# Five row tiles of the last stage change engine: from GpSimd to ScalarE

**Profiler page.** One profiled execution on the slowest core, in us unless ns is written; L12 is line 12 of the kernel. 1 busy time (PEld: TensorE's weight loads), 2 busy tenths in 40 slices (PEclk: granted clock), 3 DMA queues, 4 the chain that ended last, 5 costly groups with the idle time before them and its releaser, 6 DMA issues.

```text
span 537.4 us, 12107 instructions
## 1 busy us (share of the span) xinstructions
PE 449.6 (84%) x3338; PEld 411.4 (77%) x3338; DVE 313.4 (58%) x1009; ACT 100.3 (19%) x210; POOL 380.0 (71%) x410
## 2 busy tenths in 40 slices
PE   2888988988988988988988988888988988989681
PEld 1888977887987877877887877777777887889670
DVE  7566665555556565565565565566465565455494
ACT  6022022022022022022012112112111111100352
POOL 6777777777777777777777777777777777775301
PEclk9999999988989999999988999999998988999986
DMA  8494333333333333333333333333333333333025
GB/s 246 120 294 152 107 103 103 106 107 101 104 107 105 103 104 107 104 103 106 107 104 102 106 107 102 103 107 107 103 102 107 106 102 104 107 106 88 5 71 169
DMA packets 29544, 60.48 MB, mean 113 GB/s; under 512 B 7552, under 2 KB 17036, under 8 KB 29532
## 3 DMA queue, kind: packets, MB, share of 16 engines
q0 software_dynamic: 18768, 51.23, 32.8%
q1 hardware_dynamic: 10350, 8.90, 5.3%
q10 hardware_dynamic: 414, 0.20, 0.1%
HBM read 57.10 MB, written 3.20 MB: 112 GB/s over the span
## 4 chain that ended last, share of the span: by engine, by line
POOL 40%; issue 24%; PE 22%; DVE 7%; DVEq 3%; ACT 1%; DMA 1%; POOLq 0%; ACTq 0%
POOL rows L284 40%; PE sums L748 11%; PE proj L717 10%; DVEq L561 2%; DVE ring L539 1%; DVE ln_stats L651 1%; ACT z L441 1%; DVE ring L550 1%; DMA rows<-in_x,staged 1%; DVE z L646 1%; DVE ring L552 1%; DVE select L533 1%; DVEq L550 0%; PE proj L736 0%; POOLq L302 0%
## 5 line engine op out<-in xcount | busy, mean ns | idle before, releaser
L284 POOL DMA_INDIRECT rows<-in_x,staged x391 | 371.0, 949 | 121.0 <-issue 115.7
L748 PE MATMUL sums<-select,rows 128*128 128x128 f32 x1564 | 267.6, 296 | 63.0 <-DVE select L533 32.0
L748 PEld LDWEIGHTS sums<-select,rows 128*128 128x128 f32 x1564 | 213.5, 198 | 97.5 <-issue 49.8
L539 DVE TENSOR_TENSOR ring<-ring,sums 128x256 f32 x391 | 165.0, 422 | 155.5 <-PE sums L748 151.5
L717 PE MATMUL proj<-ring,w_sb 128*128 (+1 forms) x1664 | 250.4, 282 | 0.7 <-DVE ring L552 0.7
L717 PEld LDWEIGHTS proj<-ring,w_sb 128*128 128x128 f32 x1664 | 221.9, 198 | 0.9 <-DVE ring L552 0.9
L533 DVE TENSOR_SCALAR select<-lattice,key 128x128 f32<-128x128 f32 x391 | 122.4, 313 | 9.2 <-DVE ring L552 5.8
L350 ACT ACTIVATE staged<-source 128x4 int32 (+1 forms) x97 | 19.7, 205 | 344.5 <-PE sums L748 344.4
L397 ACT ACTIVATE ring<-zeros 128x2048 f32 x23 | 43.9, 1910 | 0.0
L550 DVE TENSOR_TENSOR ring<-ring (+1 forms) x24 | 10.2, 426 | 39.4 <-issue 39.4
L353 ACT ACTIVATE agg_t<-proj 128x128 f32 (+1 forms) x52 | 14.4, 277 | 68.5 <-PE proj L717 68.5
(11 more groups left out here) (78 smaller groups left out, 70.5 us busy)
## 6 DMA issues: line engine op xcount, KB each, us to landing
rows<-in_x,staged POOLq DMA_INDIRECT x391, 2.8
z<-in_x SPq DMA_DIRECT2D x1, 3072.0 KB
w_sb<-in_L_gnn_weight SPq DMA_DIRECT2D x1, 2048.0 KB
out<-z SPq DMA_DIRECT2D x3, 640.0 KB
out<-z SPq DMA_DIRECT2D x1, 512.0 KB
out<-z SPq DMA_DIRECT2D x1, 384.0 KB
out<-z SPq DMA_DIRECT2D x1, 256.0 KB
src_rows<-in_src ACTq DMA_DIRECT2D x1, 192.0 KB
```

The source lines that it names most:

```text
L284: pool.indirect_dma_start(out=rows[0:edges, slot, :], out_offset=None, in_=x[:, :], in_offset=bass.IndirectOffsetOnAxis(ap=indices, axis=0 ...
L539: dve.tensor_tensor(ring[:, :, :, bass.ds(at, WINDOW)], ring[:, :, :, bass.ds(at, WINDOW)], sums[:, k % SUM_SLOTS, 0:DIM].rearrange("p (h ...
L748: last = pe.matmul(sums[:, k % SUM_SLOTS, h * P:(h + 1) * P], rows[:, k, h * P:(h + 1) * P], select[:, k % SEL_SLOTS, :, :].rearrange("p r ...
```

**Old kernel.**

| what | value |
|---|---|
| time, median of 3 runs | 540.25 us (538.78 to 540.55) |
| profiled execution | 539.27 us, span 537.4 us |
| PE (TensorE) busy | 449.6 us (84%) |
| GpSimd (POOL) busy | 380.0 us (71%), of it 371.0 us issuing gathers |
| VectorE (DVE) busy | 313.4 us (58%) |
| ScalarE (ACT) busy | 100.3 us (19%) |
| mean granted TensorE clock | 0.962 of full speed |

**Reference program.**

```python
all_h = jnp.einsum('ni,rio->nro', h, weight)
msg = all_h[src, rel]
agg = jax.ops.segment_sum(msg, dst, num_segments=h.shape[0])
mean = jnp.mean(agg, axis=0)
var = jnp.mean(jnp.square(agg - mean), axis=0)
out = (agg - mean) * jax.lax.rsqrt(var + BN_EPS) * gamma + beta
...
x = _layernorm(x + out, axis=-1)     # (v - mean(v)) / sqrt(var(v) + eps) per row
```

**Modification.** The constant that lists GpSimd's row tiles becomes empty. The list of ScalarE is made of what the other two lack, so tiles 12, 16, 17, 19 and 21 join it, in ascending order within their set. By set, ScalarE normalises 5, 5, 5, 4, 3 and 1 tiles instead of 5, 5, 4, 2, 1 and 1. The waits of SyncE and TensorE go by the same lists.

```diff
 PE_ADDS = (1, 3, 6, 8, 13, 14, 18, 20, 23)
-POOL_NORMS, DVE_NORMS = (12, 16, 17, 19, 21), (23, 24)
+POOL_NORMS, DVE_NORMS = (), (23, 24)
```

**Outcome.** The edit hardly moved the run time (-0.45%).

The kernel takes 537.22 us (median of 5 runs, 536.9 to 538.09) where the kernel before takes 540.21 us (538.78 to 540.55): the ratio is 0.9955 with a 95% interval of 0.9943 to 0.9967. The profiled execution of after took 537.91 us, its span is 536.1 us. By the ratio the time fell by about 2.4 us (1.8 to 3.1 us by the interval; the medians differ by 3.0 us), where 1.85 us more were forecast.

The account below looks back on a forecast made before the run. The prediction took the set-to-set chain in the last 30 us, through to the last store, to bound the end: 2.0 us more chain less 0.15 us from the stores, on 540.25, gave 542.1 us, range 540.9 to 543.3.

Parts of the forecast that it names:

- Nothing is gained on the other side: Last stage, GpSimd: its work ends in nothing the chain waits for, so taking it off gains nothing.
- The chain's length: Last 30 us, ScalarE's chain: added tiles delay third, fourth and fifth set by 0.5 + 0.7 + 0.8 = 2.0 us.
- VectorE and tile 23: Last stage: TensorE's tile 23 work moves 0.50 us later, unnoticed by VectorE, which runs no faster without GpSimd's work.
- What the stores give back: End of kernel: stores lie further apart and the last finds less ahead of it, so 0.15 us comes off.
- strongest rival: Gather-loop scatter and spread-out transfers giving back over 0.15 us: about 540.9 us; chance of within 0.3% was 0.37.

**Why the prediction was wrong.**

The prediction said 542.1 us, slower by 0.34%, with a range of 540.9 to 543.3 us. The time is 537.2 us.

**The main cause of the measured time.** The last stage ends in a chain from set to set of row tiles (square root on ScalarE, reciprocal and shift on VectorE, normalisations on ScalarE) and then the stores by SyncE. Each engine's program closes with a DRAIN and a wait for all the others. In the kernel before, the end was set neither by ScalarE's chain nor by the stores but by GpSimd's closing drain. It ends 8.0 us behind GpSimd's last instruction, and all engines wait for it. GpSimd's last two tiles ended at 529.2, so the drain ended at 537.2 of a span of 537.4 us, while the stores had been confirmed at 533.4. The change takes GpSimd's last instruction from 529.2 to 510.75, its drain ends at 518.8, and the stores, confirmed at 535.9, end the program at 536.1. The proof is an instruction without use: with one GpSimd operation of 0.45 us put at the end of the changed kernel, its result read by nobody, the kernel took 542.7 us instead of 537.2. And with five tiles left on GpSimd, as many as before, but early ones, it took 537.05 us; with only the two latest of the five moved to ScalarE, 537.8 us.

**The step that failed** is "Nothing is gained on the other side: GpSimd's work there ends in nothing that the chain waits for". The chain doesn't wait for it, but the end of the program does. With it fell the silent step that the end moves with the last store: before, 3.8 us lay between the confirmed stores and the end of GpSimd's drain. By these numbers, once GpSimd's last instruction is out of the way the stores can come up to 3.8 us later and the kernel is still no slower; the change made them 1.3 us later (1.9 us of chain less 0.6 us), and another 1.2 us in the traced execution came from elsewhere.

**The chain's length was sized rightly.** Predicted for the tiles that ScalarE takes over were 0.5 + 0.7 + 0.8 = 2.0 us for the third, fourth and fifth set. From the third set's first normalisation to the fourth's, from that to the fifth's and from that to the sixth's took 2.81, 2.18 and 1.43 us before (starts at 523.04, 525.85, 528.03 and 529.46) and 3.30, 2.85 and 2.18 us after (524.24, 527.54, 530.39 and 532.57): 0.49 + 0.67 + 0.75 = 1.9 us more.

**VectorE and tile 23.** The prediction expected the later work of TensorE for tile 23 to go unnoticed, and VectorE to run no faster without GpSimd beside it. Both held: the chain has no wait for tile 23, and VectorE's additions took 407 ns before and 406 ns after; the one at 523.26 before, with a tile on GpSimd beside it from 523.11 to 523.66, took 0.40 us like the others.

**What the stores give back**, as they lie further apart, was put at 0.15 us. From the last issue to SyncE's drain took 2.35 us before and 1.75 us after, so 0.6 us. The prediction's strongest rival, that they give back more, came true by 0.45 us, which is too little for the 4.9 us between 542.1 and 537.2.

**What the trace of before could have told.** Its chain of waits stops at 530.3 with VectorE's closing, 7 us before the end of the span, and SyncE's waits had "SPq L77 <- PEq L77: 4.0" behind the 1.7 us that it waited for the stores. These 4.0 us after the stores were confirmed went to an engine, and the closing rows on L77 name it: GpSimd. The prediction used neither.

The Trainium skill, in "Runtime: NRT & Kernel Launch", section "The ~15µs preamble/postamble breakdown", lists a barrier of about 1.5 us behind the kernel that waits until all engines are done. No run here shows that one, as the closing rows told here stand on L77, inside the kernel's own program. The wait with which the kernel itself closes has no fixed length: SyncE spent 4.0 us in it before and 0.2 us after, as it goes by the engine that is last.

**What stays open.** Why the drain of GpSimd needs 8.0 us was not tried, nor whether it is as long in a kernel without 391 gathers on that engine. In the five kernels the last gather had been issued 17 to 39 us before GpSimd's last instruction ended, and the 8.0 to 8.1 us were the same whether that was at 510.75, 527.7 or 532.6. That last instruction was a TENSOR_SCALAR each time; no other kind was tried.

**What to carry to other kernels.**

Look at what lies between the last store's landing and the end of the span, engine by engine, before pricing a chain: where an engine's closing comes last there, work moved off its end can be worth more than its busy time. The two latest tiles kept GpSimd busy for 1.1 us, and moving them alone brought 2.7 us. Delays of the stores that don't hold up that engine are free up to the difference. Here GpSimd has to end its last instruction about 8 us before the stores are confirmed: five tiles that ended 9.7 us before cost nothing at the end, and one operation that ended 2.8 us before cost 5.5 us. When an engine is taken off a stage, price its end as well as the load on the engine that takes over.

**What the runs showed of the hardware.**

GpSimd's closing drain ended 8.0 to 8.1 us behind its last instruction in all five kernels, for a last instruction of 0.45 to 0.9 us and of 128 to 640 elements per partition (times in us from the start of the span):

| kernel | last GpSimd instruction ends | its drain ends | SyncE's drain, behind the confirmed stores | span |
|---|---|---|---|---|
| before | 529.2 | 537.2 | 533.4 | 537.4 |
| changed | 510.75 | 518.8 | 535.9 | 536.1 |
| changed, one operation at the end | 532.6 | 540.6 | 535.4 | 540.9 |
| five early tiles on GpSimd | 525.7 | 533.7 | 535.4 | 535.6 |
| three tiles on GpSimd, the two latest moved | 527.7 | 535.7 | 534.2 | 535.9 |

In each the span ends 0.2 to 0.3 us behind the later of the two. The other engines' drains were done far sooner: in the kernel before, their rows, which hold what the engine still had to finish, lasted 7 ns on SyncE, 631 on ScalarE, 901 on VectorE and 1273 on TensorE, against 9167 on GpSimd.
